# A transformer layer on 8 cores: weight casts by column slices, an earlier fold of Wo, a reordered first phase and a shorter pause

### What is the reference?

```python
# x: (8, 4096, 1024); 8 heads of 128; w1: (1024, 4096), w2: (4096, 1024); all f32
mod = (silu(c) @ wmod).reshape(8, 6, 1, -1)
sa, ca, ga, sb, cb, gb = (mod[:, i] for i in range(6))
ga, gb = sign(ga) * max(|ga|, 0.25), sign(gb) * max(|gb|, 0.25)
h = layernorm(x) * (1 + ca) + sa
q, k, v = h @ Wq + bq, h @ Wk + bk, h @ Wv + bv          # 8 heads each
p = softmax(q @ k.T / sqrt(128))
o = p @ v1 - lam * (p @ v2)   # v1, v2: v of heads 0-3 and of heads 4-7, each used twice
x = x + ga * ((0.2 * (layernorm(o) * ln_w + ln_b)) @ Wo + bo)
h = layernorm(x) * (1 + cb) + sb
x = x + gb * (gelu(h @ w1 + b1) @ w2 + b2)
```

### What does the change do?

The casts take 512 columns of all rows of w1 (and of 1024 rows of w2) where they took 128 whole rows (512 rows of w2). The fold of Wo is paced to end 28 half iterations earlier. In the first phase both products of block 0 stand ahead of the transposes of block 1, `nmA` is computed by VectorE in one instruction where GpSimd took two, ScalarE's and VectorE's order of work is changed, and Wv is loaded one block earlier. Behind a use whose last step is `norm`, `mod2`, `bound_t` or `bound_b` the pause is one half iteration.

```diff
     def atom(self):
-        self.steps.extend(self.atoms.pop(0))
+        atom = self.atoms.pop(0)
+        self.steps.extend(atom)
         if not self.atoms:
             ...
-            self.pause = 2
+            self.pause = 1 if atom[-1][0] in ("norm", "mod2", "bound_t", "bound_b") else 2
...
-            fill.give(fold_uses(), 2 * TILE_IT - 30)
+            fill.give(fold_uses(), 2 * (26 * NT - 16))
...
-        for c in range(NC):
+        qk_first(0, 0)
+        qk_first(0, 1)
+        transposes(1)
+        for c in range(1, NC):
             qk_first(c, 0)
-            if c >= 1:
-                norms(c - 1)
+            norms(c - 1)
             if c + 1 < NC:
                 transposes(c + 1)
             qk_first(c, 1)
...
         def norm(c):
-            sa.wait_ge(g_nm, 2 * c + 2)
+            rstd(c)
+            sa.wait_ge(v_nm, c + 1)
...
-        rstd(0)
         norm(0)
         hT_out(0)
-        rstd(1)
+        qk_out(0, 0)
+        qk_out(0, 1)
         norm(1)
-        for c in range(NC):
+        hT_out(1)
+        norm(2)
+        for c in range(1, NC):
             qk_out(c, 0)
             if c + 1 < NC:
                 hT_out(c + 1)
+            if c + 2 < NC:
+                norm(c + 2)
             qk_out(c, 1)
-            if c + 2 < NC:
-                rstd(c + 2)
-                norm(c + 2)
...
+        def shift(c):
+            mvv = mvA[c % 2][:, :].rearrange("p (i s) -> p i s", s=2)
+            ve.wait_ge(a_rs, c + 1)
+            stt(nmA[c % 2][:, :], mvv[:, :, 0], -1.0, rsA[c % 2][:, :], ALU.mult,
+                ALU.mult).then_inc(v_nm, 1)
...
                 stats(c + 2, range(2, 4))
+                shift(c + 2)
+                norm(c + 2)
+            if c == LAG - 1:
+                wv_combine(0)
+                wv_combine(1)
             if c == LAG:
                 wv_combine(2)
                 wv_combine(3)
             if c >= LAG:
-                v_out(c - LAG, range(2))
-            if c + 2 < NC:
-                norm(c + 2)
-            if c >= LAG:
-                v_out(c - LAG, range(2, 4))
-            if c == LAG - 1:
-                wv_combine(0)
-                wv_combine(1)
+                v_out(c - LAG)
...
-        def rstd(c):                       # GpSimd
-            ...
             elif kind == "cast":
                 n = step[1]
-                rows_of = slice(128 * (n % 8), 128 * (n % 8 + 1))
                 if n < 8:
-                    gpsimd.dma_start(w1b[rows_of, :], w1_d[rows_of, :]).then_inc(d_c[0], 16)
+                    cs = slice(512 * n, 512 * (n + 1))
+                    gpsimd.dma_start(w1b[:, cs], w1_d[:, cs]).then_inc(d_c[0], 16)
                 else:
-                    gpsimd.dma_start(w2b[512 * (n - 8):512 * (n - 7), :].rearrange("(p k) n -> p (k n)", k=4),
-                                     w2_d[512 * (n - 8):512 * (n - 7), :].rearrange("(p k) n -> p (k n)", k=4)
-                                     ).then_inc(d_c[1], 16)
+                    rs = slice(1024 * (n // 2 - 4), 1024 * (n // 2 - 3))
+                    cs = slice(512 * (n % 2), 512 * (n % 2 + 1))
+                    gpsimd.dma_start(w2b[rs, cs], w2_d[rs, cs]).then_inc(d_c[1], 16)
...
-            if c in (4, 5):
-                for q in (2 * c - 8, 2 * c - 7):
+            if c in (3, 4):
+                for q in (2 * c - 6, 2 * c - 5):
```

More of the change, by code:

```diff
@@ L420, in build_nc @@
     p_start, v_start, a_start = sem("p_start"), sem("v_start"), sem("a_start")
-    v_bn, v_mv, a_ln, a_rs, g_nm = (sem(n) for n in ("v_bn", "v_mv", "a_ln", "a_rs", "g_nm"))
+    v_bn, v_mv, a_ln, a_rs, v_nm = (sem(n) for n in ("v_bn", "v_mv", "a_ln", "a_rs", "v_nm"))
     v_h, a_h = sem("v_h"), sem("a_h")
@@ L920, in stats @@
                                bst[:, 12 * i:12 * i + 12]).then_inc(v_mv, 1)
+        def shift(c):
[3 more added lines that the diff above has]
+                ALU.mult).then_inc(v_nm, 1)
         def norm(c):
-            ve.wait_ge(a_rs, c + 1)
             if c:
@@ L967, in vector_program @@
         stats(0, range(4))
+        shift(0)
         norm(0)
@@ L973, in vector_program @@
         stats(1, range(4))
+        shift(1)
         norm(1)
@@ L1190, in gpsimd_program @@
                              ).then_inc(d_wm[j], 16)
-        def rstd(c):
[L1193 to L1199, removed]
         def squares(c, h):
```

### What did one profiled run look like?

The page is one execution under the profiler, slowest core; times in us unless marked ns, Lnnn a source line. Parts: engine busy times, 40 slices in busy tenths (PEclk is TensorE's granted clock), DMA queues, the critical chain, the costliest instruction groups (busy, mean ns, idle before and its releaser), DMA issues.

```text
span 2421.6 us, 44125 instructions; the slowest of 8 cores (2404.6 to 2421.6 us)
## 1 busy us (share of the span) xinstructions
PE 2280.1 (94%) x17340; PEld 1300.4 (54%) x17340; DVE 627.6 (26%) x1171; ACT 1360.2 (56%) x1413; POOL 287.5 (12%) x301
## 2 busy tenths in 40 slices
PE   2799999998898799999989999999999999999999
PEld 1455666665565566666655655444444444444444
DVE  2642111211111111121235565521202020211101
ACT  1645999997797699999977886203030212212030
POOL 1320000000000000000223332430101010100000
PEclk9899999999999899999989999999999999999999
DMA  9714124316509600001456677971112020211101
GB/s 176 234 36 71 28 45 58 40 28 62 46 18 90 64 10 6 10 10 28 109 143 185 182 180 197 230 213 53 53 35 87 9 79 18 70 35 53 53 18 44
DMA packets 167537, 187.96 MB, mean 78 GB/s; under 512 B 106716, under 2 KB 131368, under 8 KB 166824
## 3 DMA queue, kind: packets, MB, share of 16 engines
q1 hardware_dynamic: 148744, 148.97, 22.0%
q0 software_dynamic: 18448, 35.65, 12.3%
q10 hardware_dynamic: 144, 0.52, 0.1%
HBM read 153.66 MB, written 67.12 MB: 91 GB/s over the span
## 4 chain that ended last, share of the span: by engine, by line
PE 88%; DMA 3%; issue 3%; ACT 2%; DVE 2%; POOL 1%; another core or an unknown queue 1%; SPq 0%; DVEq 0%; ACTq 0%; POOLq 0%
PE bk L514 45%; PE sc L514 43%; ACT expT L780 2%; DMA wm<-wmod 2%; PE sc L536 1%; DMA xo<-x 1%; DVE h L889 0%; DMA xr<-x 0%; DVE Wvc L892 0%; DVE Wo_sb L892 0%; DMA x_scr<-xo 0%; DVE ao_ch L884 0%; POOL xo L1256 0%; POOL wf L1266 0%
## 5 line engine op out<-in xcount | busy, mean ns | idle before, releaser
L780 ACT ACTIVATE expT<-sc,Bneg 128x1024 bf16<-128x1024 f32 x1024 | 1103.2, 1113 | 186.2 <-PE sc L514 179.2
L514 PEld LDWEIGHTS bk<-v_aug,expT 128*128 128x128 bf16 x8192 | 547.0, 99 | 281.1 <-issue 72.8
L514 PE MATMUL bk<-v_aug,expT 128*128 128x129 bf16 x8192 | 635.4, 222 | 59.3 <-issue 32.4
L514 PE MATMUL sc<-qS,kS 128*128 128x512 bf16 x2048 | 614.8, 382 | 6.5 <-ACT expT L780 4.6
L780 ACT ACTIVATE g<-sc,vecT 128x512 bf16<-128x512 f32 x256 | 175.8, 687 | 688.4 <-PE sc L514 688.4
L514 PE MATMUL sc<-h2F,w_sb 128*128 128x512 bf16 x2048 | 447.1, 379 | 0.0
L514 PE MATMUL bk<-w2q,g 128*128 128x512 bf16 x1536 | 334.8, 379 | 0.0
L514 PEld LDWEIGHTS sc<-h2F,w_sb 128*128 128x128 bf16 x2048 | 200.6, 98 | 242.4 <-issue 1.4
L514 PE MATMUL bk<-hT,Wre 128*128 128x512 bf16 x768 | 286.0, 381 | 0.1
L514 PEld LDWEIGHTS bk<-w2q,g 128*128 128x128 bf16 x1536 | 150.2, 98 | 181.3
L514 PEld LDWEIGHTS sc<-qS,kS 128*128 128x128 bf16 x2048 | 175.0, 98 | 92.6 <-issue 23.3
(11 more groups left out here) (117 smaller groups left out, 1094.0 us busy)
## 6 DMA issues: line engine op xcount, KB each, us to landing
xr<-x SPq DMA_DIRECT2D x32, 512.0 KB, 6.7
xo<-x SPq DMA_DIRECT2D x32, 512.0 KB, 4.2
x_scr<-xo SPq DMA_DIRECT2D x32, 512.0 KB, 4.8
x1f<-x_scr SPq DMA_DIRECT2D x32, 512.0 KB, 4.0
out<-x1f SPq DMA_DIRECT2D x32, 512.0 KB, 2.9
wms<-wmod POOLq DMA_DIRECT2D x8, 1024.0 KB, 20.3
ao_scr<-ao_ch SPq DMA_DIRECT2D x32, 256.0 KB, 3.2
w1b<-w POOLq DMA_DIRECT2D x8, 1024.0 KB, 25.6
```

Of the source, the lines that this page charges most:

```text
L514: return tensor.matmul(out, lhsT, rhs, start=start, stop=stop, skip_group_check=True)
L780: return scalar.activation(out, in_, fn, bias=bias, scale=scale)
```

### What were the times without the change?

| what | value |
|---|---|
| median of 3 runs | 2433.26 us |
| runs | 2432.17 to 2613.47 us |
| the profiled execution's own time | 2423.18 us |
| span of its slowest core (core 1) | 2421.6 us |
| spans of the 8 cores | 2404.6 to 2421.6 us |
| TensorE (PE) busy | 2280.1 us, 94% |
| ScalarE (ACT) busy | 1360.2 us, 56% |
| VectorE (DVE) busy | 627.6 us, 26% |
| GpSimd (POOL) busy | 287.5 us, 12% |

### What was predicted before the run?

TensorE, busy for 94% of the span, was taken to bound the kernel, so only its gaps and slowed stretches could be won back. The terms gave 2433 - 30 - 8 - 2 = 2393 us, range 2368 to 2426 us.

### Did it help?

Run time stayed within half a per cent, up by 0.26%.

| | before | after |
|---|---|---|
| median of 20 runs each | 2434.47 us | 2439.88 us |
| ratio, 95% interval | | 1.0026 (1.0016 to 1.0036) |
| the profiled execution: own time, span of its slowest core | 2423.18, 2421.6 us | 2435.49, 2433.9 us |

The change costs 0.26%, some 6 us; forecast were 40 us less. Executions in which one half of the cores ran longer at a lower granted clock are left out of every ratio here, while the medians are of all runs. The spans of the two profiles differ by 12 us, twice that, because the profiled execution of before was quicker than all its 20 timed runs (2428.58 us the lowest).

What follows compares the result with a forecast made beforehand.

Steps and rivals of the forecast that it cites:

- 30 us won in the casts: Attention, 600 to 900 us: casts in slices of 512 columns shorten TensorE's waits, winning 30 of about 40 us.
- 8 us in the first phase: First phase: block 0's second product fills the h_bf gap, GpSimd leaves h_bf's chain, Wv comes earlier: 8 us won.
- 2 us in Wo's fold: Segment borders: Wo's fold leaves one border but comes near the one before; 2 us won.
- nothing by the pause: Pause behind uses: the shorter pause falls on a full TensorE, 0 us.
- The comparison of landing times in the prediction: DMA: a w1 cast of 128 16 KB rows lands in 25.6 us, wms with the same bytes in 20.5 us.
- The way in which the time was to end on the other side: Attention: gaps follow bytes in flight, not row length, and stay; a fold on the border costs 5 us; 2430 us.

### Why was the prediction wrong?

The prediction took 2393 us from 30 us won in the casts, 8 us in the first phase, 2 us in Wo's fold and nothing by the pause. Measured were 2439.88 us (2434.47 before), outside its range of 2368 to 2426 us.

**Main cause: the slow stretch was not made by the length of the casts' rows.** The prediction rightly saw that attention gives away time between 600 and 900 us. It put this down to the casts, whose long rows would hold a DMA engine and so what queues there and TensorE behind it, and took back 30 us by shorter rows. This step failed. What makes most of the loss, and is in both kernels, is four stores of gates, each of 512 single values of 4 bytes. With these stored in 128 runs of 16 bytes and the casts by rows as before, the kernel was 38 us faster than the kernel before (ratio 0.9842, 0.9814 to 0.9869). With the casts by columns as the only change the ratio was 1.0022 (0.9986 to 1.0058). The change leaves the gate stores as they are, and so the gaps in which TensorE waits for nothing that the profile shows ("issue"): they add up to 34.8 us after and 33.5 us before.

The trace of before had the evidence against it: two pairs of row casts, issued at 395.7 and 466.4 us, passed with TensorE 98.84% busy from 400 to 500 us. What was new at 543.8 us was the first gate store, issued within 1 us of the next load and the next pair of casts: the load of the modulation's weights (wms), which took 12.5 and 12.9 us to land the two times before, now took 30.2, and the casts 41.9 us instead of 23.5 (median of a pair). The comparison of landing times in the prediction (25.6 us for a cast, 20.5 us for a load of the same bytes) said nothing of who waits for whom, and both were themselves stretched: with the gates in runs they land in 22.1 and 13.4 us. One part of the mechanism is there: the packets of the row casts take 2.4 to 5.9 us each, and a store of a segment's output (ao_scr) beside them took 25.3 us to land where one by itself takes 2.6. But TensorE did not stall there.

**The first phase lost 2.8 us where 8 were forecast to be won.** The forecast took part of TensorE's 30.7 us of wait for the normalised rows (h_bf), and its wait for the combined weight of v (Wvc), as time to be saved. The first did fall to 20.4 us. But ScalarE now normalises ahead of the second outputs of a block, and TensorE waits 8.5 us for the keys (kS) where it waited 0.7; and VectorE normalises block 5 ahead of the last combine of Wv, and for that has to wait for the scale (rsA) that ScalarE computes. Wvc was whole 2.9 us later (median of the cores, start of its last update) although the last of Wv had landed 9 us earlier, and v's products, which stand ahead of attention, began later by the same. With the combine put ahead of that wait and nothing else changed, the first iteration of attention ended at 207.5 us instead of 212.5 (209.7 before), with the wait for kS still at 8.5 us. So the place of the combine cost some 5 us, and the other changes to the phase won 2.2 of the 8 forecast. The step that failed is to price a removed wait without asking what then ends last.

**The fold cost 3.3 us, together with the pause, where 2 were forecast to be won.** The prediction saw that the fold leaves one border of two segments and comes near the one ahead, and weighed them wrongly. Iterations 832 to 845 take 13.7 us instead of 22.9, but 800 to 816 take 28.5 instead of 17.1: VectorE's eight updates of Wo stand ahead of the segment's output there, and TensorE waits 8.0 us for it. With the fold alone put back, 800 to 864 takes 82.2 us (85.9 in the change, 82.6 before).

**The pause cost a little where 0 was forecast.** The forecast had it fall on a full TensorE. From the end of iteration 0 to that of 288, the four profiles with the short pause take 332.1 to 333.5 us, the four with the long one 330.6 to 331.7; the change takes 332.1 and the kernel before 330.9. Where these 1.2 us arise was not taken apart.

These four stages, 2.8 + 1.2 + 0.3 (iterations 544 to 800) + 3.3, make 7.6 us; measured are 6.3 us (0.26% of 2434.47, 3.9 to 8.8 us by the interval); the 1.1 us between iteration 864 and the end are within the scatter. So the change as a whole neither wins nor loses much between 288 and 544, where the casts run. The two profiles alone would have said otherwise: they lose 8 us there, and with that stretch's scatter this is no finding. It does not follow that the slices are worth nothing within the change: with the rows put back beside the rest of it, the ratio was 1.0071 (1.0044 to 1.0098) against 1.0026. What in the rest of the change evens this out was not found.

**The way in which the time was to end on the other side** named 2430 us, gaps that stay and a fold on the border. The gaps stayed and the fold did land there, but its reason, the bytes of the casts in flight, does not hold for most of the loss: with all these bytes in place, the iterations from 288 to 544 took 44 us less (309.4 against 353.6) when 8 KB of gates were stored differently. That it came near the measured time is in part luck. For the 19 us that stayed, most of them while seven casts of w2 were in flight, it is not excluded.

**What stays open.** Whether the number of the gates' pieces or their size does it, and whether such a store stalls TensorE without loads and casts beside it; what the remaining 19 us come from; and what the form of the casts is worth, which was better by columns beside the rest of the change and moved nothing that could be measured alone.

### What carries over to other kernels?

Before a stall is put down to the largest transfers in flight, look for a stretch in which the same transfers are in flight and nothing stalls, and then for what is issued just ahead of each stall, however few bytes it has. Where engines work in program order, moving work into one wait moves another wait: ask which operand of the next stage comes last then, and look at every border that the moved work can land on.

### What did the runs show of the hardware?

A store of 2 KB as 512 values of 4 bytes took 25.2 us to land (median of four, 300 to 900 us, before) and 5.7 us as 128 runs of 16 bytes. While it was under way other queues starved. By the packet records of before, the load of wms issued at 394.8 us had begun 594 of its 1024 packets 7.5 us after its issue; those issued beside a gate store at 543.1, 626.6 and 720.0 us had begun 32, 45 and 26. With the gates in runs of 16 bytes the three had begun 417, 519 and 139.

That TensorE's "issue" gaps are late code is likely by the records and was not tried by a run: the first code packet (the queue "instruction") of the stall at 560 us took 3.67 us where most took 0.9 to 1.4, and of the 44 "issue" gaps over 1.5 us that the 8 cores of before have from 300 to 900 us, 42 end 0.5 to 1.6 us behind the end of a packet of that queue.

The Trainium skill (DMA: Bandwidth & Descriptors, Specifications) puts the line for full rate at 512 bytes, below which an engine reads, modifies and writes. No run here shows a step at that line: runs of 16 bytes lie below it as single values do, and with them most of the stall was gone. Nor do landing times by themselves show what a small store does to others: stores of ao_scr, 1024 pieces of 256 bytes, took 25.3 and 20.7 us beside casts, as long as the gates, and TensorE did not stall.

The casts by rows went as 32 packets of 32 KB each and by columns as 1024 of 1 KB: from 300 to 900 us the queue of GpSimd has 15,872 packets more after, 16 times 992. The landing times of 25.6 and 28.1 us hardly differ.
